# Three more weight blocks have their low parts formed by TensorE and ScalarE in a fused vision tower

## The edit

The blocks `up0`, `up1` (the expansion) and `sgu` (the shared experts), each 128 partitions by 2 x 384, join the list of those whose low part is formed by TensorE and copied by ScalarE. The widths in both steps are taken from the block in place of the fixed 512, and the waits on VectorE's low parts count by a list of their own. The lists of steps of TensorE, ScalarE and VectorE are written anew.

```diff
-LOW_ON_PE = [p[0] for p in PIECES if p[0].startswith("egu")]
+LOW_ON_PE = [p[0] for p in PIECES if p[0].startswith("egu") or p[0] in ("up0", "up1", "sgu")]
+LOW_ON_DVE = [p[0] for p in PIECES if p[0] not in LOW_ON_PE]
...
                 elif n >= RING:
-                    sp.wait_ge(lo_done, n - RING + 1)
+                    sp.wait_ge(lo_done, LOW_ON_DVE.index(PIECES[n - RING][0]) + 1)
...
-                nc.scalar.activation(lo[name][:, :, :], PA[:, :, 0:512], ACT.Copy).then_inc(act_low, 1)
+                nc.scalar.activation(lo[name][:, :, :], PA[:, :, 0:PIECES[PIECE_AT[name]][3]], ACT.Copy).then_inc(act_low, 1)
...
-                pe.wait_ge(lo_done, PIECE_AT[name] + 1)
+                pe.wait_ge(lo_done, LOW_ON_DVE.index(name) + 1)
...
+                cols = PIECES[n][3]
                 for k in range(2):
-                    mm(PA[:, k, 0:512], ident32, raw[n % RING][:, 512 * k:512 * k + 512], start=True, stop=False, skip_group_check=True)
-                    last = mm(PA[:, k, 0:512], minus_ident[:, :], hi[name][:, k, :], start=False, stop=True, skip_group_check=True)
+                    mm(PA[:, k, 0:cols], ident32, raw[n % RING][:, cols * k:cols * k + cols], start=True, stop=False, skip_group_check=True)
+                    last = mm(PA[:, k, 0:cols], minus_ident[:, :], hi[name][:, k, :], start=False, stop=True, skip_group_check=True)
...
 PE_ORDER = _order(
-    "F0:tok0 F0:tr1a F0:tr1b F1:tok0 F0:k F0:kt F1:tok1 F0:v F0:rt F0:r L:egu0 F1:tr1a F1:tr1b L:egu1 L:egu2 F0:o0 F1:k",
+    "F0:tok0 F0:tr1a F0:tr1b F1:tok0 F0:k F0:kt L:up0 F1:tok1 F0:v L:up1 F0:rt F0:r L:sgu L:egu0 F1:tr1a F1:tr1b L:egu1 F1:k",
...
 ACT_ORDER = _order(
-    "W:cls W:mask W:k F0:tok0 W:v W:r W:rf F0:ln1 Z0:x0 F0:tr1a F0:tr1b W:up0 W:up1 F0:k F0:kt W:router F0:vt F1:tok0",
-    "L:minus F1:tok1 F0:kf F0:v W:sgu F0:rt F0:r F0:exps W:egu0 W:egu1 F0:weights F1:ln1 L:egu0 F1:tr1a W:egu2 L:egu1 W:egu3",
+    "W:cls W:mask L:minus F0:tok0 W:k W:v W:r F0:ln1 Z0:x0 W:rf F0:tr1a F0:tr1b W:up0 W:up1 F0:k F0:kt F0:vt F0:kf L:up0",
+    "W:router W:sgu F0:v F1:tok0 F1:tok1 L:up1 F0:rt F0:r F0:exps L:sgu W:egu0 F0:weights F1:ln1 W:egu1 L:egu0 F1:tr1a",
...
 DVE_ORDER = _order(
-    "W:cls W:mask W:k F0:stats1 F0:mean1 F0:square1 F0:var1 F0:ln1 W:v W:r W:rf F0:tr1 W:up0 W:up1 F0:scan0 F0:scan1",
-    "W:router F0:e1 F0:sb0 F0:sb F1:stats1 F0:top0 F1:mean1 F0:top W:sgu F1:square1 F0:sub0 F1:var1 F0:sub1 F0:sub2 F0:sa",
+    "W:cls W:mask F0:stats1 F0:mean1 F0:square1 F0:var1 W:k F0:ln1 W:v W:r W:rf F0:tr1 F0:scan0 F0:scan1 F0:e1 F0:sb0 F0:sb",
+    "F1:stats1 F0:top0 W:router F1:mean1 F1:square1 F1:var1 F0:top F1:ln1 F0:sub0 F0:sub1 F0:sub2 F0:sa F0:ab00 F0:ab01",
```

## The computation

```python
h = tokens(x, W); h = concat([cls_tok, h], axis=1)
# block 1, on layernorm(h)
a = ln(x, ln1); k = a @ Wk_a.T; v = a @ Wv_a.T; sr = sigmoid(a @ Wr_a.T)
x = x + sr * bi_wkv(decay / T, first / T, k, v) @ Wo_a.T
a = ln(x, ln2); kf = square(relu(a @ Wk_f.T))        # the expansion, 192 -> 768
x = x + sigmoid(a @ Wr_f.T) * (kf @ Wv_f.T)
h = h + x
# block 2, on layernorm(h)
c = route(x)                                         # 4 of 16 experts, 2 of 4 groups
out_e = (silu(x @ gWg + gbg) * (x @ gWu + gbu)) @ gWd + gbd
shared = (silu(x @ sWg + sbg) * (x @ sWu + sbu)) @ sWd + sbd
h = h + einsum('te,teh->th', c, out_e) + shared
```

## Baseline

| | before |
|---|---|
| median of 3 runs | 268.29 us (267.98 to 271.24) |
| the profiled execution's own time | 268.65 us |
| its span | 266.8 us |
| TensorE products (PE) busy | 233.7 us, 88% |
| VectorE (DVE) busy | 195.0 us, 73% |
| ScalarE (ACT) busy | 147.6 us, 55% |
| chain that ended last | PE 65%, DVE 16%, ACT 9%, issue 5% |

### Its profile

How to read it: one execution, slowest core, us unless ns; L and a number is a source line. 1 busy time by engine, 2 the same in 40 slices (tenths; PEclk the granted TensorE clock), 3 DMA queues, 4 the chain that set the end, 5 groups by cost and what they waited for, 6 DMA issues and landing times.

```text
span 266.8 us, 4316 instructions
## 1 busy us (share of the span) xinstructions
PE 233.7 (88%) x1436; PEld 211.5 (79%) x1436; DVE 195.0 (73%) x496; ACT 147.6 (55%) x305; POOL 18.0 (7%) x24
## 2 busy tenths in 40 slices
PE   0484968588878999999999999999999999999994
PEld 0373428465557899998999999999999999899993
DVE  4459898999997999989986599877731445654442
ACT  2489886989449997462756894144444332122220
POOL 4100402030011000030010000101000010000000
PEclk9998699999999999999999999999999999999999
DMA  5679550000000280000002430000014510014311
GB/s 150 210 254 337 176 184 2 0 0 0 0 2 1 47 195 2 2 0 0 4 26 68 174 105 4 0 1 0 2 30 160 164 37 2 1 35 106 68 34 37
DMA packets 12823, 17.49 MB, mean 66 GB/s; under 512 B 2144, under 2 KB 10882, under 8 KB 12674
## 3 DMA queue, kind: packets, MB, share of 16 engines
q1 hardware_dynamic: 11272, 16.20, 20.7%
q10 hardware_dynamic: 1530, 1.02, 1.4%
HBM read 16.22 MB, written 0.99 MB: 65 GB/s over the span
## 4 chain that ended last, share of the span: by engine, by line
PE 65%; DVE 16%; ACT 9%; issue 5%; DMA 2%; POOL 1%; SPq 0%; DVEq 0%; POOLq 0%; ACTq 0%
PE PG L958 17%; PE PA L978 15%; PE PG L960 11%; PE PF L978 4%; PE PA L1162 3%; DVE S L721 3%; PE PQ L958 2%; PE PX L995 2%; PE PF L995 2%; DVE K L745 2%; DMA w_tok<-in_w_tok 2%; PE PF L985 1%; DVE S L726 1%; DVE hid L901 1%; POOL rstd L374 1%
## 5 line engine op out<-in xcount | busy, mean ns | idle before, releaser
L553 ACT ACTIVATE act<-PG,columns 128x222 f32<-128x222 f32 (+3 forms) x56 | 28.4, 506 | 63.7 <-PE PG L960 60.0
L958 PE MATMUL PG<-stack,hi_egu 128*128 128x222 f32 (+1 forms) x288 | 62.1, 324 | 0.8 <-DVE hid L901 0.5
L901 DVE SCALAR_TENSOR_TENSOR hid<-PG,columns,act 128x222 f32<-128x222 f32 (+1 forms) x52 | 27.1, 520 | 30.9 <-PE PG L960 15.7
L958 PEld LDWEIGHTS PG<-stack,hi_egu 128*128 128x128 f32 x288 | 45.2, 190 | 4.9 <-DVE hid L901 2.9
L978 PE MATMUL PA<-w_ed,hid 128*124 128x192 f32 (+1 forms) x240 | 46.0, 327 | 0.7 <-DVE hid L914 0.7
L960 PE MATMUL PG<-stack,lo_egu 128*128 128x222 f32 (+1 forms) x192 | 42.7, 304 | 0.0
L978 PEld LDWEIGHTS PA<-w_ed,hid 128*124 128x124 f32 (+1 forms) x240 | 38.6, 183 | 1.1 <-issue 1.0
L960 PEld LDWEIGHTS PG<-stack,lo_egu 128*128 128x128 f32 x192 | 31.7, 190 | 0.0
L374 POOL TENSOR_TENSOR rstd<-var,minus_half 112x2 f32<-112x2 f32 (+3 forms) x12 | 15.2, 1266 | 198.7 <-DVE var L647 198.7
L914 DVE TENSOR_TENSOR hid<-hid,gates 128x222 f32<-128x222 f32 (+1 forms) x48 | 21.7, 463 | 8.2 <-DMA gates<-c_rows 7.4
L978 PE MATMUL PF<-w_down,mix_hid 128*124 128x192 f32 (+1 forms) x120 | 23.2, 327 | 0.2 <-ACT mix_hid L525 0.2
(11 more groups left out here) (230 smaller groups left out, 418.6 us busy)
## 6 DMA issues: line engine op xcount, KB each, us to landing
gates<-in_w_egu SPq DMA_DIRECT2D x6, 512.0 KB, 4.0
gates<-c_rows SPq DMA_DIRECT2D x16, 138.8 KB, 2.8
gates<-c_rows SPq DMA_DIRECT2D x16, 92.5 KB, 2.7
w_ed<-in_w_ed SPq DMA_DIRECT2D x1, 1152.0 KB, 8.0
gates<-c_rows SPq DMA_DIRECT2D x12, 83.2 KB, 2.8
gates<-in_w_up SPq DMA_DIRECT2D x2, 384.0 KB, 3.7
pat<-in_patches SPq DMA_DIRECT2D x2, 370.0 KB, 4.2
gates<-c_rows SPq DMA_DIRECT2D x16, 46.2 KB, 2.6
```

Of the source, the lines that this page charges most:

```text
L553: nc.scalar.activation(act[128 - gate:128, n % 2, 0:G.n], PG[0:gate, gate_bank(n), 0:G.n], ACT.Silu, bias=bias).then_inc(act_silu, 1)
L901: V_.scalar_tensor_tensor(out, PG[part, 1, 0:G.n], bias, act[part, i, 0:G.n], ALU.add, ALU.mult).then_inc(mul_done, 1)
L958: mm(out, w_hi[:, slot, cols], x[:, p, 0:G.n], start=(p == 0), stop=False, skip_group_check=True)
```

## Timing with the edit

Run time went up by 1.3%.

The changed kernel takes 272.92 us (median of 4 runs, 272.71 to 273.81); the kernel before took 268.49 us beside it (median of 4, 267.98 to 271.24). The ratio is 1.0129, 95% interval 1.0081 to 1.0176: slower by 4.4 us. The profiled execution took 272.71 us, its span is 270.8 us.

A forecast was written before the change was run, and what follows sets the result against it. Up to about 90 us the first groups' fronts bind, a chain through VectorE with ScalarE close behind; later TensorE. The terms -0.95 + 0.8 - 1.0, about -1.2 us, gave 267.1 us, 263.5 to 270.5 us in 8 of 10 cases.

The forecast's parts named there:

- the rest of the lists: New order of the other steps in the engines' lists, ordered for the freed VectorE: taken as worth about 1 us, -1.0.
- the subtractions of `up0` and `up1`: VectorE's 1.83 us before the first scan: worth almost nothing, as VectorE still idled 0.73 us until ScalarE brought K.
- 0.95 us back for `sgu`: VectorE's subtraction for `sgu`, the only one standing in the chain of the first scan: -0.95 us.
- 0.8 us of ScalarE's copies charged: Three added copies, 2.3 us of ScalarE, which hardly has room from 20 to 30 us: a third charged to the chain.
- The size of the products themselves: Twelve added products on TensorE of about 0.44 us, 5.3 us in all; TensorE has the room before 90 us.
- the new list's effects on the wait for GpSimd's root: VectorE's 1.22 us wait for group 1's root: the new list may partly fill or lengthen it; expected to cancel.
- The strongest way to a slower time: Ring buffers freed some 3 us later by `up0`, `up1`; expert blocks, high parts, group 1's front slip 3 us: 271.3 us.
- That later only TensorE's start and its total count: After about 90 us TensorE is nearly full, and only when it starts and its total work matter.

## Review

### Why the prediction was wrong

The prediction was 267.1 us, with 270.5 us as its upper bound; measured were 272.92 us. It forecast 1.2 us less than before, and the kernel became 4.4 us slower. That the change stays within 2%, to which it gave 87%, came true, but not by its sum.

**The main cause.** The rewritten lists cost most of the time, and the moved low parts little of it in these traces. The lists put group 1's work ahead of the last steps of group 0's front between 37 and 47 us. On VectorE the split of group 1's stack (1.05 us) went between the halves of group 0's reciprocal, and group 1's first scan, which waits 2.45 us for K, went ahead of the sum `x` that ends group 0's front. On TensorE group 1's k products went ahead of group 0's output products, which `x` needs, behind a gap of 3.25 us from which the low part of `egu2` was taken; behind this gap the granted clock was 0.50, and the products took 5.78 us, against 3.30 us when the gap was filled with products that nobody reads. Putting this stretch alone into the kernel before made it slower by 1.62% (0.88 to 2.37), 273.60 against 268.80 us, while the whole change costs 1.29%. Every kernel measured took 209.6 to 210.8 us from the start of group 1's scan of sums (`S<-E,S`) to the end, and that start moved from 56.80 to 61.20 us, 3.86 of the 4.40 us behind the same scan of group 0. With the old stretch put back into the changed kernel, the time between the two scans fell from 30.86 to 27.14 us (27.00 before). By the median that kernel was 0.66% over the kernel before and not 1.29%, with intervals that overlap, as its traced execution lost 1.91 us ahead of group 0's scan.

**The step that failed: "the rest of the lists ... I take as worth about 1 us".** The term of -1.0 us for the new order of steps had the wrong sign. The new lists without the moved low parts cost 3.1 us (273.32 against 270.18 us, 1.14%, interval 0.73 to 1.54). The sign was assumed, not read. The diff allowed reading it: in the new list of VectorE `F1:scan0` stands ahead of `F0:x1s`, in that of TensorE `F1:k F1:kt` ahead of `F0:o0`, and the trace of the kernel before had K ready at 44.43 us on ScalarE and `x` at 42.19 us on VectorE. Whoever puts a step that waits for K ahead of one that ran 2.2 us before K was there has to show that K comes earlier now; it came at 44.54 us.

**That the subtractions of `up0` and `up1` give VectorE almost nothing: right.** Without the two of `up0` and `up1` VectorE waits 2.71 us for K where it had waited 0.73 us, and its first scan starts at 20.72 us, not earlier than the 20.18 us of before.

**0.95 us back for `sgu`, 0.8 us of ScalarE's copies charged: mis-sized.** The net was to be -0.15 us. Of the two kernels with the new lists, the one with moved low parts starts group 0's scan of sums 1.28 us later (30.34 against 29.06 us); 0.87 us of that were there ahead of the first added product, so 0.4 us are left for the added work, 0.6 us more than assumed. With slower products at the start it was more: with the old stretch put back into the changed kernel, the way from VectorE's scan of K to the scan of sums took 10.87 us and not 9.62. The size of the products themselves was about right: a block takes TensorE 1.65 us at the full clock (23.28 to 24.93 us for `up1`), 4.95 us for three against 5.3 us predicted. (The trace has 18 records for the twelve products, since each product with the raw weight is two records that overlap.) But they stand ahead of group 0's v and r products, and what counts is that delay, not TensorE's free time as a share of a slice. With the moved low parts in the old lists, where they waited 2.14 us for minus the identity, group 0's scan of sums came 3.83 us late, and the kernel took 1.3% more (274.03 against 270.18 us).

**That the new list's effects on the wait for GpSimd's root cancel: right for the pair.** VectorE waits 1.22 us for it before and after. With the new lists and the low parts left on VectorE it was 0.35 us.

**The strongest way to a slower time, 3 us of lateness of the expert blocks because the ring's buffers come free later: the size was near, the mechanism was not it.** `egu0`'s high part did start 3.1 us late (28.89 against 25.78 us), but ScalarE was busy without a gap from 25.1 us up to there, so it was its own list and the added copies that delayed it and no buffer; and group 1's stack, to which that lateness should have led, was split at 39.29 us, earlier than the 40.45 us of before. Nor was the added work needed for the loss: with the new stretch alone none was added, and the kernel was as slow.

**That later only TensorE's start and its total count: right on the start, and it is the useful half.** A delay of 4.40 us of one scan became 4.0 us of span.

### What to carry to other kernels

When lists of in-order engines are rewritten, look first at pairs of steps that changed places, and ask of each whether the one now in front waits for something that comes later than the one behind it was done; the old trace has both instants. A change of the work and a change of the order belong in two measurements: here each cost 1.1 to 1.3% alone for a reason of its own, and both together 1.3%. To find where a loss arises, pick two or three events that every variant has and subtract: what stays equal (here the 210 us after group 1's scan of sums) needs no reading.

### What the runs showed of the hardware

- The clock of TensorE comes up at another moment in executions with the same instructions up to there. In the changed kernel's trace the first k products of group 0 (18.7 us) took 0.65 and 0.38 us, with the granted clock at 1.00 from 18 to 22 us; with the gap filled, which changes nothing before 38 us, it was 0.50 there, the same products (18.4 us) took 0.98 and 0.63 us, and the identity products behind them still 1.51 us for two. Group 0's scan of sums came 1.59 us later. The Trainium skill, page "TensorE: Matmul & The Clock Gate", section "What's actually happening", says that the low clock is the default that activity releases, and that the moment of it differs from run to run; these two traces agree on the second.
- The granted clock of a row can read 1.00 where the durations say otherwise. With the old stretch put back into the changed kernel it reads 1.00 from 14 to 24 us, and yet the first k products took 0.98 and 0.63 us, as in the trace that reads 0.50 there. The durations of like products are the surer sign at the start of the kernel.
- The changed kernel with the old stretch fell into two levels in its ten executions, four at 269.04 to 269.52 us and six at 271.20 to 272.18 us. The profiled one, of the upper level (271.99 us), had the slow k products at 18 us. That the lower level is the one with the fast ones was not shown.
- In the changed kernel an idle time of 3.25 us on TensorE was followed by a granted clock of 0.50 from 41 to 46 us, 2.48 us more for ten products of K and the output products (5.78 against 3.30 us with the gap filled), three quarters of the gap's own length once more.
- The new lists need four more table loads of ScalarE, ten against six, by the groups of lines of ScalarE in the changed kernel, where the kernel before has three loads at `act`'s line, two at E's and none at mx's:

```profile
L554 ACT ACT_TABLE_LOAD x5 | 6.4, 1283 | 0.1
...
L473 ACT ACT_TABLE_LOAD x2 | 2.6, 1283 | 0.0
L478 ACT ACT_TABLE_LOAD x2 | 2.6, 1283 | 0.0
```

  They come where the fronts' exponentials and the experts' activations alternate in ScalarE's list, from 98 to 111 us and from 156 to 167 us, and cost it 5.1 us (4 x 1.283). No share of the loss was found in them: the kernel with the new lists alone has the same ten, and from group 1's scan of sums on all took the same 210 us.
